# Cross attention of a four-layer decoder: unrolled steps in groups of two, and maxima from 64-row tile pairs

## The diff under test

The cross attention is written out for all batches instead of looping, with the step numbered u over all of them. Steps go in groups of two: both steps' scores, a pair of maxima, both weighted sums, another pair. The maxima use the high parts alone, 64 rows of contraction: the first product of a pair in rows 0 to 63 of the array, the second in rows 64 to 127. So the second array of keys and the array of low queries get 128 rows with the data in the upper 64; rows 0 and 1 hold the ones and the shift, and the other lower rows are cleared by GpSimd. Weighted sums of both halves go to bank 4 and are copied out by ScalarE; the denominators go to bank 5. Four slots of a batch have no pair, next to the reciprocals; four of a batch's twenty pairs are made during the batch two before. The weighted sums read the context array directly, and GpSimd's copies of it are gone.

```diff
@@ context
             def _(pool):
+                pool.memset(k.kv_h1[0:DL, :], 0.0).then_inc(blanked, 1)
                 pool.wait_ge(tables, 32)
...
-                dve.memset(k.kv_h1[DL:DL + 2, :], 1.0).then_inc(cleared, 1)
-
-                dve.memset(k.kv_h1[0:DL, B * L:], 0.0).then_inc(cleared, 1)
+                dve.wait_ge(blanked, 1)
+                dve.memset(k.kv_h1[0:2, :], 1.0).then_inc(cleared, 1)
+
+                dve.memset(k.kv_h1[DL:2 * DL, B * L:], 0.0).then_inc(cleared, 1)
...
-                    dve.tensor_copy(k.kv_h1[0:DL, at], k.kv_hl[0:DL, at])
+                    dve.tensor_copy(k.kv_h1[DL:2 * DL, at], k.kv_hl[DL:2 * DL, at])
@@ queries, plain and rotated
+            @block.gpsimd
+            def _(pool):
+                pool.memset(k.q_l[0:DL, :, :], 0.0).then_inc(sem["blank"], 1)
@@ slots of the maxima
+GROUPS_OF_TWO = STEPS // 2
...
+EARLY_PAIRS = 4
+NO_TOPS = ((3, 1), (4, 1), (9, 0), (10, 0))
+TURN = 9
+SUM_OF_LAST, SUM_OF_FIRST = 3, 9
+OUTPUT = 7
...
+def tops_slots():
+
+    order = [(g, x) for g in range(GROUPS_OF_TWO) for x in range(2) if (g, x) not in NO_TOPS]
+    late = [slot for slot in order if slot[0] < TURN]
+    early = [slot for slot in order if slot[0] >= TURN]
+    table = {slot: (1, EARLY_PAIRS + n) for n, slot in enumerate(late)}
+    table.update({slot: (2, n) for n, slot in enumerate(early)})
+    return table
@@ GpSimd
-                def stage(b, t):
-                    pool.wait_ge(sem["weighted"], SLOTS + STEPS * b - LT + t + 1)
-                    pool.tensor_copy(kv[:, t, :], k.kv_tok[:, b, t, :]).then_inc(sem["staged"], 1)
@@ TensorE
-                def top_of(b, n, bank):
-                    t, at = n // len(TOP_AT), TOP_AT[n % len(TOP_AT)]
-                    return pe.matmul(k.banks[:, bank, 0:TOP], k.q_hh[:, b, t * P:(t + 1) * P],
-                                     k.kv_hl[:, bass.ds(b * L + at, TOP)], start=True, stop=True)
+                def top_of(b, n, bank, row):
+                    t, at = n // len(TOP_AT), b * L + TOP_AT[n % len(TOP_AT)]
+                    rows = slice(DL * row, DL * (row + 1))
+                    keys = k.kv_h1 if row else k.kv_hl
+                    return pe.matmul(k.banks[:, bank, 0:TOP], k.q_hh[rows, b, t * P:(t + 1) * P],
+                                     keys[rows, at:at + TOP], start=True, stop=True)
...
                     for n in range(2 * p, min(2 * p + 2, QT * len(TOP_AT))):
-                        ins = top_of(b, n, 6 + n % 2)
+                        ins = top_of(b, n, 6 + n % 2, n % 2)
...
-                        ins = pe.matmul(k.banks[DL * c:DL * (c + 1), 4 + half, 0:NT], kv[:, t, :],
+                        ins = pe.matmul(k.banks[DL * c:DL * (c + 1), 4, 0:NT], k.kv_tok[:, b, t, :],
                                         weights[:, c * NT:(c + 1) * NT], start=t == 0, stop=t == LT - 1)
...
+                for p in range(EARLY_PAIRS):
+                    top_pair(1, p)
+                scores(0)
+                scores(1)
+                for b in range(B):
+                    for g in range(GROUPS_OF_TWO):
+                        u = STEPS * b + 2 * g
+                        if u + 2 < STEPS * B:
+                            scores(u + 2)
+                            scores(u + 3)
+                        if g == TURN and b + 1 < B:
+                            turn_tops(b + 1)
+                        if g == OUTPUT and b >= 1:
+                            output(b - 1)
+                        for job in tops_in(b, g, 0):
+                            top_pair(*job)
+                        weigh(u)
+                        weigh(u + 1)
+                        if g == SUM_OF_LAST and b >= 1:
+                            total(b - 1, 1)
+                        if g == SUM_OF_FIRST:
+                            total(b, 0)
+                        for job in tops_in(b, g, 1):
+                            top_pair(*job)
@@ ScalarE
+                    act.copy(raw[:, v % 2, :], k.banks[:, 4, 0:NT]).then_inc(sem["raw"], 1)
+
+                for u in range(STEPS * B):
+                    exponentials(u)
+                    if u % LT == 1 and u >= LT:
+                        empty(u // LT - 1)
+                empty(2 * B - 1)
@@ VectorE
-                    dve.tensor_copy(raw[:, half, :], k.banks[:, 4 + half, 0:NT]).then_inc(sem["raw"], 1)
...
+                    if v >= 0:
+                        if (g, x) == (0, 0):
+                            join_two(v)
+                        if (g, x) == (2, 0):
+                            join_last(v)
+                        if (g, x) in ((3, 1), (4, 1)):
+                            invert(v, 2 * (g - 3))
+                            invert(v, 2 * (g - 3) + 1)
+                        if (g, x) == (5, 0):
+                            normalize(v)
...
+                    if (g, x) == (5, 1):
+                        join_two(v + 1)
+                    if (g, x) == (8, 1):
+                        join_last(v + 1)
+                    if (g, x) == (9, 0) and b + 1 < B:
+                        make_shift(b + 1)
...
+                for p in range(EARLY_PAIRS):
+                    top_pair(1, p)
+                for b in range(B):
+                    for g in range(GROUPS_OF_TWO):
+                        for x in range(2):
+                            for job in tops_in(b, g, x):
+                                top_pair(*job)
+                            between(b, g, x)
```

More of the change, by code:

```diff
@@ L457, in context @@
         high, low, scaled = k.sem("ctx_high"), k.sem("ctx_low"), k.sem("ctx_scaled")
+        blanked = k.sem("ctx_blanked")
         def load(sp, b, j):
@@ L586 @@
 QUERY_SEMS = ("loaded0", "loaded1", "tables", "x_high", "x_low", "merged", "copied", "combined", "w_high", "w_low", "big",
-              "taken", "rotated", "absorbed", "high", "low", "padded")
+              "taken", "rotated", "absorbed", "high", "low", "padded", "blank")
 class Queries:
@@ L965 @@
 TOP_PAIRS = (QT * len(TOP_AT) + 1) // 2
[L968 to L977, removed]
+EARLY_PAIRS = 4
[10 more added lines that the diff above has]
+    return table
+TOPS_SLOTS = tops_slots()
 def cross_attention(k, name):
@@ L1004, in cross_attention, with weights_of @@
         sem = k.sems("cross", (
-            "staged", "scored", "exped", "weighted", "paired", "quaded", "joined", "summed", "raw", "recip", "normed",
+            "scored", "exped", "weighted", "paired", "quaded", "joined", "summed", "raw", "recip", "normed",
             "tops", "tops_used", "topped", "turned", "shift_high", "shifted", "shift_in", "out", "added", "cleared"))
-        def weights_of(s):
+        def weights_of(u):
+            s = u % STEPS
             return pr[:, s % SLOTS, :] if s % LT < LT - 1 else pr_last[:, :]
@@ L1013, in queries, with tops_in @@
             return q[:, b, half * 2 * NT:(half + 1) * 2 * NT].rearrange("p (i j s) -> p j i s", j=2, s=S)[:, c]
[L1015 to L1019, removed]
         def tops_before(b):
             return QT + TOP_PAIRS * (b - 1)
[L1025 to L1029, removed]
+        def tops_in(b, g, x):
+            if (g, x) in TOPS_SLOTS:
+                ahead, p = TOPS_SLOTS[g, x]
+                if b + ahead < B:
+                    return [(b + ahead, p)]
+            return []
         with nc.Block() as block:
@@ L1040, in _, with add_two @@
-                with sp.Fori(1, B) as b:
-                    place_shift(b, b + 1)
             @block.gpsimd
             def _(pool):
-                pool.sem_inc(sem["paired"], 2)
-                def stage(b, t):
-                    pool.wait_ge(sem["weighted"], SLOTS + STEPS * b - LT + t + 1)
-                    pool.tensor_copy(kv[:, t, :], k.kv_tok[:, b, t, :]).then_inc(sem["staged"], 1)
[L1051 to L1054, removed]
+                def add_two(n):
+                    pool.wait_ge(sem["exped"], 2 * n + 2)
+                    if n >= 2:
+                        pool.wait_ge(sem["quaded"], n // 2)
@@ L1055, in add_two, with add_four @@
                     pool.tensor_tensor(pair[:, n % 2, :], weights_of(2 * n), weights_of(2 * n + 1), ALU.add)\
                         .then_inc(sem["paired"], 1)
[L1058 to L1062, removed]
+                def add_four(m):
+                    pool.wait_ge(sem["paired"], 2 * m + 2)
+                    if m >= QUADS:
+                        pool.wait_ge(sem["joined"], 2 * (m // QUADS))
@@ L1063, in add_four @@
                     pool.tensor_tensor(quad[:, m % QUADS, :], pair[:, 0, :], pair[:, 1, :], ALU.add)\
                         .then_inc(sem["quaded"], 1)
[L1066 to L1076, removed]
@@ L1077, in _ @@
-                pool.tensor_copy(kv[:, :, :], k.kv_tok[:, 0]).then_inc(sem["staged"], LT)
-                batches(pool, batch)
+                for m in range(2 * QUADS * B):
+                    add_two(2 * m)
+                    add_two(2 * m + 1)
+                    add_four(m)
             @block.tensor
```

(172 more changed lines are left out.)

20 lines of the change are left out of this document (8 added, 12 removed).

## What the kernel has to compute

```python
q_hk = (hidden_q @ Wq.T).reshape(b, s, H, K)            # 8 x 100 queries, 16 heads
q_big = jnp.einsum('bshk,hkq->bshq', q_hk, w_kc_q)      # rotated in the second and third layer
kv_rope = kv_c * cos[None] + _rotate_half(kv_c) * sin[None]
q_r = jnp.einsum('bshq,hqr->bhsr', q_big, W_qr)
k_r = jnp.einsum('bld,hdr->bhlr', kv_rope, W_kr)
scores = jnp.einsum('bhsr,bhlr->bhsl', q_r, k_r)
attn = jax.nn.softmax(scores, axis=-1)
ctx_c = jnp.einsum('bhsl,bld->bhsd', attn, kv_rope)
ctx_lat = jnp.einsum('bhsd,hkd->bshk', ctx_c, w_kc_kv)
out = ctx_lat.reshape(b, s, H * K) @ Wo.T
```

## The kernel as it stood

| what | value |
|---|---|
| time, median of three runs | 3146.44 us (3146.08 to 3146.45) |
| profiled execution, its time and its span | 3147.68 us, 3145.9 us |
| busy over the span: TensorE, VectorE, ScalarE, GpSimd | 85%, 59%, 34%, 38% |
| one stretch of 53.0 us in a cross attention (436 to 489 us): TensorE, VectorE, ScalarE, GpSimd busy | 51.5, 34.7, 20.1, 36.6 us |
| granted TensorE clock in that stretch | 1.00 |

### One profiled run, no edit

How to read it: one execution, slowest core, us unless ns; L and a number is a source line. 1 busy time by engine, 2 the same in 40 slices (tenths; PEclk the granted TensorE clock), 3 DMA queues, 4 the chain that set the end, 5 groups by cost and what they waited for, 6 DMA issues and landing times. The chain is left out here.

```text
span 3145.9 us, 45681 instructions
## 1 busy us (share of the span) xinstructions
PE 2662.1 (85%) x13734; PEld 1358.8 (43%) x13734; DVE 1854.6 (59%) x2885; ACT 1063.9 (34%) x1723; POOL 1189.8 (38%) x899
## 2 busy tenths in 40 slices
PE   2889899996998989799998798899899995840778
PEld 2555233333554756233333455664333332420555
DVE  5544566663665556666663665566666653468456
ACT  2333333333443322233333343321333342410333
POOL 1200567673000324376766001143667673006210
PEclk9979999997999989899999799898999997865879
DMA  2011000000221011000000110010000001101001
GB/s 60 14 43 55 1 1 0 0 0 29 60 61 41 0 60 39 1 1 0 0 0 9 51 60 18 27 52 21 1 0 0 0 0 38 44 5 21 11 20 51
DMA packets 68462, 70.61 MB, mean 22 GB/s; under 512 B 33808, under 2 KB 49773, under 8 KB 67921
## 3 DMA queue, kind: packets, MB, share of 16 engines
q1 hardware_dynamic: 68376, 69.52, 7.6%
HBM read 66.65 MB, written 2.69 MB: 22 GB/s over the span
## 5 line engine op out<-in xcount | busy, mean ns | idle before, releaser
L1199 ACT ACTIVATE L_xattn_pr<-banks 128x800 f32<-128x800 f32 x528 | 441.8, 837 | 794.3 <-PE banks L1122 762.6
L1214 DVE TENSOR_REDUCE L_xattn_top<-banks 128x2 f32<-128x964 f32 (+1 forms) x420 | 477.4, 1137 | 374.9 <-PE banks L1086 374.9
L1055 POOL TENSOR_TENSOR L_xattn_pair<-L_xattn_pr 128x800 f32<-128x800 f32 x240 | 455.3, 1901 | 335.0 <-ACT L_xattn_pr L1199 329.6
L1135 PE MATMUL banks<-L_xattn_pr,L_xattn_kv 128*64 128x400 f32 x2112 | 470.6, 524 | 0.0
L1086 PE MATMUL banks<-kv_hl,L_xattn_q_hh 128*128 (+1 forms) x936 | 279.6, 384 | 48.8 <-DVE L_xattn_top L1214 26.4
L1119 PE MATMUL banks<-L_xattn_q_hh,kv_hl 128*128 (+1 forms) x1152 | 297.9, 340 | 11.1 <-DMA L_xattn_q_l<-L_xattn_shift 11.1
L1063 POOL TENSOR_TENSOR L_xattn_quad<-L_xattn_pair 128x800 f32<-128x800 f32 x144 | 271.2, 1883 | 67.9 <-DVE L_xattn_whole L1248 59.7
L1122 PE MATMUL banks<-L_xattn_q_l,kv_h 66*128 (+1 forms) x1152 | 292.0, 334 | 0.0
L362 POOL COPY L_attn_q_st<-L_attn_qT 128x100 f32 (+1 forms) x48 | 12.9, 268 | 655.5 <-ACT L_attn_kT L321 504.2
L1119 PEld LDWEIGHTS banks<-L_xattn_q_hh,kv_hl 128*128 (+1 forms) x1152 | 66.1, 98 | 370.4 <-issue 269.1
L1491 PE MATMUL banks<-L_ffn_src_h,L_ffn_gu_h 128*128 128x400 f16 x584 | 198.0, 339 | 14.4 <-DVE L_ffn_src_l L1640 14.4
(11 more groups left out here) (265 smaller groups left out, 4730.6 us busy)
## 6 DMA issues: line engine op xcount, KB each, us to landing
L_ffn_gu<-in_L_ffn_gu SPq DMA_DIRECT2D x73, 256.0 KB, 2.5
L_xattn_raw<-in_L_xattn_raw SPq DMA_DIRECT2D x48, 384.0 KB, 3.0
L_ffn_dn<-in_L_ffn_dn SPq DMA_DIRECT2D x65, 128.0 KB, 2.0
L_xattn_rkr<-in_L_xattn_rkr SPq DMA_DIRECT2D x48, 80.0 KB, 2.9
ctx_raw<-in_ctx SPq DMA_DIRECT2D x8, 352.0 KB
L_attn_wo<-in_L_attn_wo SPq DMA_DIRECT2D x4, 256.0 KB, 4.5
L_ffn_expert_of<-in_L_ffn_expert_of SPq DMA_DIRECT2D x1, 1024.0 KB, 6.5
L_ffn_wd<-in_L_ffn_wd SPq DMA_DIRECT2D x1, 1024.0 KB, 4.5
```

The costliest lines, as they stand in the source:

```text
L1055: pool.tensor_tensor(pair[:, n % 2, :], weights_of(2 * n), weights_of(2 * n + 1), ALU.add)\
L1135: ins = pe.matmul(k.banks[DL * c:DL * (c + 1), 4 + half, 0:NT], kv[:, t, :], weights[:, c * NT:(c + 1) * NT], start=t == 0, stop=t == LT - 1)
L1199: act.activation(weights_of(s)[0:m, :].rearrange("p (c n) -> p c n", c=2), k.banks[0:m, 2 * (s % 2):2 * (s % 2) + 2, 0:NT], ACT.Exp).then_ ...
L1214: dve.tensor_reduce(top3[:, 2 * p:2 * p + n], k.banks[:, 6:6 + n, 0:TOP], X, ALU.max)\
```

## Measured

New time over old: 1.0051, so slower.

The kernel became a little slower: 3163.32 us median (3159.97 to 3164.83, five runs) against 3146.44 us (3145.17 to 3149.86, five runs), a ratio of 1.0051, 95% interval 1.0036 to 1.0066. The forecast was 3066 us.

The account below looks back on a forecast made before the run. The prediction took TensorE to set the pace in the cross attentions: 3146 - 63 (pairs) - 23 (grouping) - 13 (VectorE wait) + 10 (clear) + 9 (pairs ahead of first scores) = 3066 us, 8 times in 10 between 3005 and 3118.

Parts of the forecast that it names:

- TensorE sets the pace: Cross attentions: TensorE's work follows without gaps inside a batch, the only idle time shown being 1.26 us for VectorE's reduction.
- the joins: VectorE's additions in the cross attentions: they still fall between two pairs' reductions, so only half of 26 us was credited.
- The slower case: Array halves don't overlap, pairs pay two more shape changes (67 us), reductions hold up TensorE: about 3210 us; slower 0.10.
- The pair of maxima: Cross attentions: both products run side by side in different array halves, saving 0.15 us for each of 420 pairs, 63 us.
- The GpSimd clear ahead of VectorE's 9.76 us memset: A clear added before VectorE's memset of the same row length, where only VectorE's work follows: 10 us more.
- The pairs ahead of the first scores: Four pairs wait for reductions of 1.16 us, partly under the shift's transfer: 3 us in each of three layers, 9 us.
- The wait for the reductions of a pair: TensorE's wait for VectorE in the cross attentions, 21 batches x 1.26 = 26 us: half credited as gain, 13 us.
- The grouping of steps in twos: Cross attentions: halves the changes between fp16 scores and fp32 weights; 288 fewer changes of 0.08 us give 23 us.

## Review

### Why the prediction was wrong

The forecast was 3066 us (3005 to 3118), faster than the 3146.44 us before; the kernel took 3163.32 us.

The main cause is a wait that the prediction did not have. In each half of a batch VectorE joins GpSimd's three sums of four in two additions. The second join now comes so late that GpSimd, which needs it before it may write its next sum of four, stops for about 9 us in most halves (367.9 us over 42 waits, in 48 halves). Its sums of two stand behind in order, so the buffers of the weights stay taken, ScalarE's exponentials stop (291.7 us of waiting for sums of two, 31.7 before), and TensorE waits 86.0 us ahead of score products that showed no such wait before. With six places for the sums of four instead of three, and nothing else moved, the kernel took 3061.14 us: the wait and the slow clock behind it cost 102 us. TensorE's idle time ahead of the scores fell by 85.8 us and its busy time by 34.6 us (2570.4 to 2535.8), while its waits ahead of the maxima rose by 20.3 us.

Point by point:

- "In the cross attentions TensorE sets the pace." It held before and, but for waits for the reductions, with the wait away; it was false in the changed kernel: there a chain through VectorE's order, GpSimd's order and ScalarE's buffers set it, though no one of these engines was busy all the time. This step failed.
- The prediction weighed the joins as load on VectorE, which could hold up the reductions. It did not ask who waits for a join, and so put this wait at nothing. The sums of four waited for joins already (59.7 us in 39 waits, 1.5 us each), and no score product showed a wait for an exponential. The change moved both sides apart: scores of two steps are now issued ahead of the weighted sums, so exponentials and GpSimd's sums can run further ahead, while the second joins went from steps 3 and 15 to steps 4 and 17. With these joins at steps 2 and 14 of VectorE's order the changed kernel took 3041.72 us, with the same work. GpSimd's waits were then still 5.7 us each (223.7 us in 39 waits), though the joins stood a step earlier than before the change, which fits sums that run further ahead.
- The slower case that the prediction gave (the array's halves don't overlap, 3210 us) did not happen. Both products of a pair start at the same moment, 585.17 us in one case, and the next work starts 0.31 us later, where a pair cost 0.43 us before.
- The pair of maxima, forecast 0.15 us less and 63 us in all, was nearly right: 0.12 us and 51.9 us, waits included, measured by taking the maxima from all 128 rows again with the wait away. In the changed kernel, where the wait stands, the same undoing cost only 15.4 us. A pair now takes 0.31 us and not the 0.21 us that the prediction gave for perfect overlap. The rest fits the Trainium skill, page "TensorEngine Tiling (Array Packing)", Key Properties, by which a change of tiling mode drains the engine; no run here separates it.
- The GpSimd clear ahead of VectorE's 9.76 us memset, forecast 10 us: right. It took 9.79 us, and VectorE's memset started at 27.47 us instead of 17.40.
- The pairs ahead of the first scores, forecast 9 us, cost less. The first exponential came 12.2 us later in the first layer, of which 10.1 are the memset, and the time from the last exponential of one cross attention to the first of the next grew by only 1.5 us and shrank by 0.2 us: 3.4 us in all, by an estimate that gives the pairs all that the memset does not explain.
- The wait for the reductions of a pair, 26 us before, of which 13 us were to be gained, rose instead: TensorE waited 26.4 us for them before, 43.8 us after, and 64.3 us with six places for the sums of four.
- The grouping of steps in twos, forecast 23 us, gave more; this term was sized too small. With six places and the maxima from all 128 rows again, two steps with their pairs took 3.85 us, against 4.06 us before. These 0.21 us over 288 groups are about 60 us by estimate. That kernel took 3113.06 us, 36 us less than the kernel before on that chip, although the memset is in it. No run separates the grouping from the other edits.

So the terms that were named sum to about what the kernel does once the wait is away: 3061 us against a forecast of 3066. That is partly luck: the grouping gave more than forecast, while the pairs gave less and the waits for the reductions grew. What decided the outcome is that a term was missing: its 102 us are more than the 88 us by which the kernel without that wait beats the kernel before.

### What to carry to other kernels

When steps are regrouped or issued further ahead, list for every buffer who frees it and where that instruction stands in its engine's order, in steps, before and after; a small harmless wait in the profile (here 1.5 us of GpSimd for VectorE) marks a place to look at. How long a wait may grow unharmed depends on the buffers behind it: here waits of 5.7 us left the scores without a wait, and waits of 8.8 us did not. An engine that is 37% busy can set the pace when it works in order and its one late input holds buffers of others. Before giving up a change that gains nothing, look for work that shrank and a wait that grew by as much: here moving two joins in VectorE's order was worth 122 us.

### What the hardware showed unexpectedly

VectorE's first join, which adds two fp32 tensors from SBUF, took 999 ns before, 1806 ns in the changed kernel and 1946 ns with six places for GpSimd's sums of four, and GpSimd's sum of four grew from 1883 to 2178 ns in the last of these. The reduction of the maxima, which reads PSUM, stayed at 1134 to 1137 ns. Lines by group of instructions, the kernel before and then the one with six places:

```profile
L1242 DVE TENSOR_TENSOR L_xattn_whole<-L_xattn_quad 128x800 f32<-128x800 f32 x48 | 48.0, 999 | 30.3 <-POOL L_xattn_quad L1063 30.3
```
```profile
L1246 DVE TENSOR_TENSOR L_xattn_whole<-L_xattn_quad 128x800 f32<-128x800 f32 x48 | 93.4, 1946 | 0.0
```

In the kernel before, none of GpSimd's 144 sums of four ran while VectorE joined, by their start times and durations; short copies of GpSimd did, and it was these that got longer, from 236 to 772 ns on average. With six places 66 sums of four overlapped a join and took 2524 ns on average, the others 1886 ns. In another meeting of that kernel GpSimd's sum of two ran from 593.02 to 594.90 us; a join that started at 593.45 us took 2.30 us, where one took 0.98 us in the changed kernel, and ended 0.85 us after that sum. This agrees with the Trainium skill, page "SBUF — State Buffer", SBUF: two separate sides, by which a VectorE operation with two SBUF inputs and a GpSimd operation that reads SBUF exclude each other on a shared pair of ports. No run here took one of the two away with all else equal.
